# Router logits computed transposed on four column groups of PE, with the router's matrix stationary

## What was changed

The router's matrix becomes the stationary operand: it is kept in a 128 x 32 tile whose last 24 columns are zero, and the four blocks of `x2T` stream past it, each on a column group of its own, so that the transposed logits of block `t` land on the partitions from `32 t` on. ScalarE copies that 128 x 128 block to `lgT`, and PE turns it back with one transpose into the second 128 columns of `W2`, where VectorE reads eight columns for each block. In the rounds the copy stands between the copies of `x2T` and `x1T`, and the transpose stands behind `turn_x1`. In the loop over expert tiles all that follows the last unit's logits moves by one step.

```diff
--- before.py
+++ after.py
@@ -133,7 +133,8 @@
         STEPS = 7
         rpow = sb("rpow", [P, STEPS, 2 * NST])
         yd = sb("yd", [P, 2, P]); wsum = sb("wsum", [P, 2, P])
-        wr = sb("wr", [P, NE]); g8 = sb("g8", [NE, 20]); wgT = sb("wgT", [16, NE])
+        LW = P // UB
+        wr = sb("wr", [P, LW]); lgT = sb("lgT", [P, P]); g8 = sb("g8", [NE, 20]); wgT = sb("wgT", [16, NE])
 
         xk = sb("xk", [P, 2, UT]); ct_in = sb("ct_in", [P, 2, UT])
         sz = sb("sz", [P, UN, 2, UT])
@@ -181,7 +182,7 @@
             "z_ready z_gated g_ready mixed ln1_sum ln1_var ln1_eps ln1_rstd ln1_shift x1_ready x1_kept x1T_ready "
             "x1T_copied q_ready qbd_ready k_ready k_copied v_ready v_copied "
             "scores shifted exp_ready summed recip_ready attn_ready ctx_ready ctx_copied "
-            "proj ln2_sum ln2_var ln2_eps ln2_rstd ln2_shift x2_ready x2T_ready x2T_copied logits diff_ready "
+            "proj ln2_sum ln2_var ln2_eps ln2_rstd ln2_shift x2_ready x2T_ready x2T_copied logits_raw logits_kept logits diff_ready "
             "gate_exp ranked best below onehot counted pos_ready placed score_ready seen_ready idx_ready pads_out pad_ready counts pads_at table_ready "
             "dve act rowT rowT_copied hidden gelu with_bias y_ready res_ready var3 rstd3 "
             "shift3 out_ready").split()}
@@ -468,8 +469,14 @@
                     pe.wait_ge(S["x2T_copied"], u + 1)
                     pe.wait_ge(S["ln2_sum"], u + 1)
                     for t in range(UB):
-                        last = mm(W2[:, t * NE:(t + 1) * NE], x2T[:, t, :], wr[:, :], start=True, stop=True)
-                    last.then_inc(S["logits"], 1)
+                        last = mm(W2[t * LW:(t + 1) * LW, 0:P], wr[:, :], x2T[:, t, :], start=True, stop=True)
+                    last.then_inc(S["logits_raw"], 1)
+
+            def turn_logits(u):
+
+                if real(u):
+                    pe.wait_ge(S["logits_kept"], u + 1)
+                    tr(W2[:, P:2 * P], lgT[:, :], ident).then_inc(S["logits"], 1)
 
             def positions(u):
 
@@ -567,6 +574,7 @@
                 scores(a + 1, 1)
                 route_logits(a - 1)
                 turn_x1(a + 2)
+                turn_logits(a - 1)
 
             for u in range(UN - 3):
                 gates(u)
@@ -591,6 +599,7 @@
             turn_rows(1)
             route_logits(z - 1)
             context(z, 3)
+            turn_logits(z - 1)
             hidden(1)
             turn_rows(2)
             project(z)
@@ -604,8 +613,10 @@
                 if t == 5:
                     route_logits(z)
                 if t == 6:
+                    turn_logits(z)
+                if t == 7:
                     positions(z)
-                if t == 7:
+                if t == 8:
                     counts(1, UN)
 
         @block.scalar
@@ -729,6 +740,13 @@
                     at_least(act, S["logits"], u)
                     A(x2T[:, :, :], W0, ACT.Identity).then_inc(S["x2T_copied"], 1)
 
+            def keep_logits(u):
+
+                if real(u):
+                    act.wait_ge(S["logits_raw"], u + 1)
+                    at_least(act, S["logits"], u)
+                    A(lgT[:, :], W2[:, 0:P], ACT.Identity).then_inc(S["logits_kept"], 1)
+
             def route_exp(u):
 
                 if real(u):
@@ -750,6 +768,7 @@
                     gate(UN - 2)
                     copy_keys(UN - 2)
                 copy_x2T(a - 1)
+                keep_logits(a - 1)
                 copy_x1T(a + 2)
                 exps(a + 1, 1)
                 copy_context(a)
@@ -800,6 +819,7 @@
             copy_x2T(z - 1)
             copy_rows(0)
             copy_rows(1)
+            keep_logits(z - 1)
             route_exp(z - 1)
             copy_context(z)
             nc.scalar.preload_act_table_set("gelu_and_others")
@@ -813,7 +833,9 @@
                     normed_x2(z)
                 if t == 4:
                     copy_x2T(z)
-                if t == 6:
+                if t == 5:
+                    keep_logits(z)
+                if t == 7:
                     route_exp(z)
                 for o in range(NT):
                     if OUT_STEP[o] == t:
@@ -826,6 +848,7 @@
             V.memset(ones_f[:, :], 1.0).then_inc(S["ones_done"], 1)
             V.memset(ones_b[:, :], 1.0)
             V.memset(mh[:, :], -0.5)
+            V.memset(wr[:, :], 0.0)
             V.memset(g8[:, 19:20], 0.5)
             V.memset(used[:, :, :], 0.0)
             link(V.memset(seen[:, :, :], 0.0))
@@ -896,9 +919,9 @@
                 dve.wait_ge(S["wg_turned"], 1)
                 V.tensor_copy(wgT[:, :], W2[0:16, 0:NE]).then_inc(S["wgT_ready"], 1)
                 dve.wait_ge(S["router_mm"], 1)
-                link(V.tensor_copy(wr[:, :], W2[:, 16:16 + NE]))
-
-                V.tensor_copy(pr[:, 0, :], wr[:, :]).then_inc(S["wr_kept"], 1)
+                link(V.tensor_copy(wr[:, 0:NE], W2[:, 16:16 + NE]))
+
+                V.tensor_copy(pr[:, 0, :], wr[:, 0:NE]).then_inc(S["wr_kept"], 1)
 
             def layer_norm(xs, st, mv, nm, done):
 
@@ -910,7 +933,7 @@
                 link(last)
                 V.tensor_reduce(nm[:, :], mv[:, :, 0:1], AX.X, ALU.add, negate=True).then_inc(done, 1)
 
-            lg = W2[:, 0:UB * NE].rearrange("p (t e) -> p t e", t=UB)
+            lg = W2[:, P:2 * P].rearrange("p (t e) -> p t e", t=UB)[:, :, 0:NE]
             pos = W0[:, 0:UB * NE].rearrange("p (t e) -> p t e", t=UB)
 
             def maximum(u, j):
@@ -1202,16 +1225,16 @@
                 residual(t - 2)
                 if t == 2:
                     first_taken()
-                if t == 5:
+                if t == 6:
                     best_logit(z)
                     best_rank(z)
-                if t == 6:
+                if t == 7:
                     count(z)
                     own_positions(z)
                     gate_score(z)
-                if t == 8:
+                if t == 9:
                     middle_counts()
-                if t == 9:
+                if t == 10:
                     middle_table()
                 if t == 15:
                     middle_taken()
```

## The program it belongs to

```
red    = x @ w_red                                   # x: 4096 tokens x 128
logits = red @ (wg / max(norm(wg), 1e-4)).T          # 4096 x 8
gates  = softmax(logits, axis=1)
idx    = argmax(gates, axis=1)
h      = gelu(x @ w1[idx] + b1[idx])                 # only the chosen expert is computed
out    = (h @ w2[idx] + b2[idx]) * gates[idx]
x      = layernorm(x + out)
```

## The kernel as it stood

| what | value |
|---|---|
| median of three executions | 308.43 us |
| the profiled execution's own time | 306.93 us |
| span of its trace | 305.1 us |
| PE busy | 261.7 us (86%) |
| VectorE (DVE) busy | 236.9 us (78%) |
| GpSimd (POOL) busy | 199.6 us (65%) |
| ScalarE (ACT) busy | 180.1 us (59%) |
| span 85 to 180 us: PE, VectorE, GpSimd busy | 94.04, 89.57, 79.77 of 95 us |
| span 230 to 285 us: PE, VectorE, GpSimd busy | 52.58, 43.41, 33.16 of 55 us |

### Profiler output for the unedited kernel

The page is one execution under the profiler, slowest core; times in us unless marked ns, Lnnn a source line. Parts: engine busy times, 40 slices in busy tenths (PEclk is TensorE's granted clock), DMA queues, the critical chain, the costliest instruction groups (busy, mean ns, idle before and its releaser), DMA issues.

```text
span 305.1 us, 7629 instructions
## 1 busy us (share of the span) xinstructions
PE 261.7 (86%) x2452; PEld 221.0 (72%) x2452; DVE 236.9 (78%) x693; ACT 180.1 (59%) x448; POOL 199.6 (65%) x206
## 2 busy tenths in 40 slices
PE   3998859999999999999999995769978899999700
PEld 3453447878888788887888884659877899999700
DVE  4996087899899999999999987455685897868930
ACT  4653746284755747557475632356558688898810
POOL 4306963674848798898888986557177773464770
PEclk9999989999999999999999997988999999999975
DMA  5981020020200812101001000584546987888100
GB/s 146 362 324 34 0 71 0 3 71 0 71 2 1 328 56 69 37 2 56 17 2 34 3 20 27 144 242 113 160 132 155 281 238 202 258 260 248 41 24 0
DMA packets 19895, 32.30 MB, mean 106 GB/s; under 512 B 3759, under 2 KB 9219, under 8 KB 19729
## 3 DMA queue, kind: packets, MB, share of 16 engines
q1 hardware_dynamic: 16832, 26.87, 30.0%
q0 software_dynamic: 2656, 4.84, 4.5%
q10 hardware_dynamic: 368, 0.11, 0.2%
HBM read 26.97 MB, written 5.28 MB: 106 GB/s over the span
## 4 chain that ended last, share of the span: by engine, by line
PE 49%; DVE 18%; SPq 8%; issue 7%; ACT 6%; DMA 5%; POOL 5%; POOLq 1%; ACTq 0%
PE ps L426 16%; PE ps L520 5%; PE ps L415 5%; PE ps L537 4%; PE ps L368 4%; DMA late<-in_w1b 4%; PE ps L439 3%; SPq L277 3%; SPq L271 3%; PE ps L390 3%; POOL E L1241 2%; PE ps L471 2%; SPq L283 2%; DVE E L926 2%; DVE late L872 2%
## 5 line engine op out<-in xcount | busy, mean ns | idle before, releaser
L1241 POOL TENSOR_TENSOR E<-E,re 128x1024 f32<-128x1024 f32 x31 | 73.3, 2364 | 23.9 <-DVE re L936 23.7
L426 PE MATMUL ps<-E,cst 128*128 128x128 f32 x512 | 68.3, 289 | 7.6 <-DVE re L936 4.0
L426 PEld LDWEIGHTS ps<-E,cst 128*128 128x128 f32 x512 | 62.4, 199 | 16.0 <-ACT E L645 9.5
L1341 POOL DMA_INDIRECT out<-ot,xr x39 | 38.3, 983 | 23.6 <-ACT ot L794 16.3
L537 PE MATMUL ps<-sz,late 128*128 x312 | 43.2, 283 | 4.5 <-DVE rsd L1154 2.1
L520 PE MATMUL ps<-xrT,late 128*128 128x128 f32 x312 | 42.8, 282 | 3.0 <-DMA late<-in_w1b 2.4
L784 ACT ACTIVATE late<-ps,late 128x128 f32<-128x128 f32 x156 | 44.4, 382 | 0.0
L1311 POOL DMA_INDIRECT expert_lists<-x,idx x32 | 32.0, 1001 | 16.4 <-DVE x L1020 8.2
L537 PEld LDWEIGHTS ps<-sz,late 128*128 128x128 f32 x312 | 38.6, 195 | 5.7 <-issue 5.4
L645 ACT ACTIVATE E<-E 128x1024 f32<-128x1024 f32 x32 | 33.7, 1054 | 14.1 <-DVE E L926 13.9
L520 PEld LDWEIGHTS ps<-xrT,late 128*128 128x128 f32 x312 | 38.8, 196 | 4.4 <-DMA late<-in_w1b 3.5
(11 more groups left out here) (189 smaller groups left out, 431.6 us busy)
## 6 DMA issues: line engine op xcount, KB each, us to landing
late<-in_w1b SPq DMA_DIRECT2D x39, 322.0 KB, 4.1
xr<-expert_lists SPq DMA_DIRECT2D x39, 65.0 KB, 3.2
E<-in_x_t SPq DMA_DIRECT2D x8, 256.0 KB, 6.0
qbd<-in_ctx_t SPq DMA_DIRECT2D x8, 256.0 KB, 6.1
xk<-in_x_tok SPq DMA_DIRECT2D x8, 256.0 KB, 3.2
ct_in<-in_ctx_t SPq DMA_DIRECT2D x8, 256.0 KB, 3.0
sz<-in_w SPq DMA_DIRECT2D x1, 2048.0 KB, 9.9
out<-ot,xr POOLq DMA_INDIRECT x39, 3.7
```

The lines of the kernel that those rows point to most:

```text
L426: last = mm(SM, ident, E[:, j, h, :], start=(h == 0), stop=(h == H - 1))
L1241: G.tensor_tensor(E[:, j, :, :], E[:, j, :, :], re[:, j % 2, :].unsqueeze(1).to_broadcast([P, H, P]), ALU.mult).then_inc(S["attn_ready"], 1)
L1341: G.indirect_dma_start(out=out, out_offset=bass.IndirectOffsetOnAxis(ap=xr[:, t % NR, P + 1:ROW].bitcast(U32), axis=0), in_=ot[:, t % NO, ...
```

## Expected

It took PE and VectorE as nearly full in the unit pipeline and PE as pacing the loop over tiles once the second table releases the DMA queue; -1.2 + 0.3 + 2.4 = +1.5 us gave 309.9 us, range 306.8 to 312.2.

## Measured

The kernel now needs 1.2% more time.

Six executions of the changed kernel took a median of 311.75 us (308.96 to 312.12), six of the kernel before 308.1 us (306.79 to 309.88; the three told ahead are among them). The ratio is 1.0125, with a 95% interval from 1.0081 to 1.0169: slower by 3.65 us. The profiled execution of the changed kernel took 308.96 us, the quickest of its six, against 306.93 us in the profile before. So the two traces show 2.0 us of the difference, and the runs beside them show more.

The account below looks back on a forecast made before the run.

Parts of the forecast that it names:

- the place of the loss: The loop over expert tiles, where the last unit's router and the second table move by one step; 2.4 us lost.
- The sum: Whole kernel: -1.2 us from the rounds, +0.3 for the seventh unit's router, +2.4 in the loop over tiles, +1.5 us.
- The step: Loop over expert tiles: the last unit's router and table come one VectorE step later, delaying row reads and PE; 2.4 us.
- PE full to the end: Loop over expert tiles, after the late rows: PE has no free time left and can't win the 2.4 us back.
- PE's products for the logits: Router in each round: eight passes shrink from 1.06 to 0.32 us; with the transpose's 0.15, PE gets some 0.6 us shorter.
- the gain of a round: Rounds of the unit pipeline: VectorE can't follow PE's 0.6 us, so 0.25 us a round over five rounds, 1.2 us.
- The longer way of the seventh unit's logits: Ahead of the first gelu: the copy and the transpose lengthen the seventh unit's router by about 0.3 us.
- The gain ahead of the loop: Before the loop over expert tiles: 1.2 us gained in five rounds, less 0.3 us for the seventh unit's router.

## Looking back

### Why the prediction was right, and where its terms were off

The main cause of the measured outcome is the one step by which the last unit's router, and with it the second table of tiles, moves in the loop over expert tiles. With these steps alone moved in the kernel before, it took 311.63 us against 307.36 us (ratio 1.0137, interval 1.0094 to 1.018); the whole change took 311.75 us against 308.1. With the steps put back and the new logits kept for all eight units it took 307.88 us against 307.36 (1.0016, 0.9984 to 1.0048).

- **The forecast was slower, 309.9 us, in a range up to 312.2; it measured 311.75.** The sign and the place of the loss were right. The sum had +1.5 us, the runs show +3.65, so the time lies near the upper end of the range.
- **The step was said to cost 2.4 us, one step of VectorE, because the DMA queue waits for the table and PE for the rows. The mechanism holds; the size was too small.** Moved alone, the step costs 4.3 us. In its trace the table ends at 232.68 us in place of 229.52, so 3.2 us later, and PE turns the first rows behind it at 235.97 in place of 232.89, 3.1 us later. One step was longer than 2.4: VectorE came to the table 1.7 us later and took 5.3 us for its two parts in place of 3.9, as it stood 1.30 us between them, where it hadn't stood before. The other 1.2 us arise behind the rows, where the forecast had PE full to the end and no term. There PE first lost more: it was busy for 0.03 of the 2 us from 234, and then the granted clock was 0.61 and 0.54 in the two next stretches of 2 us, where the kernel before kept 1.00. The Trainium skill, page "TensorE: Matmul & The Clock Gate", section "What's actually happening", states these two levels, 1.2 and 2.4 GHz, and that an idle TensorE falls to the lower one; the traces agree, with a granted clock of 0.50 in the lowest stretches. But the kernel before waited twice for weights soon after (0.40 and 0.54 us), so PE, 4.5 us late behind the low clock, was 2.8 us late six us on; then it waited 1.10 us for weights itself and was 4.65 us late. So PE did win time back there, and lost it again, at waits for weights; why the last of them arises no run shows.
- **PE's products for the logits were said to shrink from 1.06 to 0.32 us, and the transpose to take 0.15.** They took 0.43 us as a group; by the time until the next work starts, 0.36 in place of 0.91. The transpose held PE for 0.23. The Trainium skill, page "TensorEngine Tiling (Array Packing)", section "Performance Considerations", advises this swap with four column groups for a narrow moving operand, and its overview gives up to 4 times. Here the products got 2.5 times shorter (0.91 to 0.36), and 1.5 times with the transpose (0.91 to 0.59).
- **VectorE was said to cap the gain of a round at 0.25 us. That reason was wrong.** The round got 0.34 us shorter (19.14 to 18.80), and VectorE's waits for PE's scores stayed at 2.0 us in five rounds, where they were 2.1: these waits weren't what PE's saving could remove. In PE's order 0.55 us are saved in the products and 0.23 paid for the transpose, and the queries start 0.18 us later behind the products ahead of them (0.93 in place of 0.75), as they wait longer for `x1T` (2.6 us in five rounds, 1.9 before). That leaves 0.14 us; of the other 0.20, the turn of `x1` gave 0.08 (0.49 in place of 0.57), and the rest was not followed up. What sets the 18.80 us stays open: with about 0.5 us a round less work for GpSimd the round was the same. The first expert tile came 1.86 us sooner in the changed kernel's trace.
- **The longer way of the seventh unit's logits was put at 0.3 us.** From the first expert tile to the first second-layer product the changed kernel's trace has 8.14 us in place of 7.64, so 0.5. But three traces with the direct logits for this unit spread from 7.64 to 8.07 us, with a median of 7.91, and five with the new ones from 7.86 to 8.30, with a median of 8.14. So 0.3 is not refuted, and not shown either.
- **The gain ahead of the loop, 0.9 us net, was counted in full in the sum. No run shows it at the end.** With the last unit on its old logits and steps and the other seven on the new ones, the kernel took 307.06 us against 307.36 (0.999, interval 0.9953 to 1.0027), although its rounds have the 18.80 us. That is 0.3 us, and the interval leaves room for up to 1.4, so 0.9 is not excluded. In its trace a lead of 0.67 us went in two waits of PE for weights (0.73 and 0.67 us) at full clock. With 40% of most weight loads left out, this kernel took 305.46 us and the kernel before with the same part left out 305.37; in that pair of traces a lead of 1.32 us went in a stretch at a granted clock of 0.50. So the part of the loads that was left out is not the whole reason, and what takes the lead stays open.

The term that was mis-sized is thus the later table: 2.4 us in the sum, 4.3 measured, which is 1.9 of the missing 2.15 us. The gain ahead of it (0.9 us net, about 0.3 measured) may be the rest, within the noise of the runs.

### What to carry to other kernels

When an operation is turned into two with a copy between, look at who else is tied to its place in the program: here the saving of 0.34 us in each round was real, and moving what follows the last one by one loop step cost 4.3 us, 3.1 of them because a table that a DMA queue waits for hangs on it. Put the extra operation between two others in the same step rather than in a step of its own: done so, the kernel was back within 0.5% of the time before, though not below it. And test the engine that a chain names by making it faster alone, before building on it: the chain here named GpSimd, and taking about 0.5 us a round off GpSimd left the round at 18.80 us.

### What the runs showed of the hardware

A wait of PE can be followed by a stretch at low clock while PE has work. In both traces with the later table, a stand of PE of about 2 us (1.85 and 2.26) was followed by two stretches of 2 us at a granted clock of 0.54 to 0.61. With the last unit back on its old logits and steps PE stood 1.15 us for the same rows, and the clock was 0.50 and 0.65 in the two stretches of 2 us from 234 us. In the kernel before, where PE stood 0.90 us, it stayed at 1.00. The time lost in such a stretch need not remain: behind the stand of 2.26 us PE was 4.5 us later than in the kernel before, and 6 us on 2.8 us. These falls differ from run to run of one kernel: of 40 executions of the kernel before, the 25 with a mean granted clock of at least 0.955 had a median of 306.90 us, the 15 below it 308.07. They don't sort the times of every kernel: of the ten executions with the old logits and steps for the last unit, the three from 0.955 on had 307.10 us, the seven below it 307.02.
